# Attention and a routed expert layer: expert tiles of 256 entries, with the up weights as the stationary operand

## The chip, the cores and the metric

One Trainium2 chip; the kernel runs on one of its cores. The metric is the device time in microseconds (us); lower is better. Times are the median of several executions, and one further execution was recorded by the profiler. The engines are TensorE (PE; its weight loads are listed as PEld), VectorE (DVE), ScalarE (ACT), GpSimd (POOL) and SyncE (SP), which only issues DMAs here.

## The reference

```python
x = L0_attn_x                                    # (16, 512, 256) float32
x = x + attention(layernorm(x))                  # 16 heads of 16, two score entries masked
n = layernorm(x)
scores = (n @ router_w.T + router_b) / max(temperature, 0.1)   # 8 experts
gates = sinkhorn(scores, 3 iterations)           # per batch, over experts and tokens
vals, idx = top_k(gates, 2); w = vals / (sum(vals) + 1e-8)
g = relu(n @ wg[e]); p = n @ wp[e]               # 256 -> 512, for each expert e
y = (g * p) @ wo[e]                              # 512 -> 256
x = x + n + sum over the two chosen experts of w * y
```

8192 tokens choose two of eight experts each: 16384 entries (token, expert, weight). The reference computes every expert for every token; the kernel computes only the chosen ones.

## The kernel before

The kernel has two stages. In the attention stage it walks over 16 batches of 512 tokens in 64 units each; a table (MISC) and a planner (route_places, all_jobs) say in which unit each projection, transpose and step of the router stands on each engine. For each group of batches the router's result goes out by indirect DMA from GpSimd ("scatter", L1243) into a list in DRAM, slots_scratch: a region for each expert, an entry being 8 bytes, the token's row and its weight. The normalized rows go to xn_scratch, and out receives x + n.

The expert stage takes these lists in tiles of 128 entries of one expert. As each expert's list is padded up to full tiles, 135 tiles are always computed. VectorE works out, on one partition, a table of 135 columns: where each tile's list begins and which expert it has (L1115 to L1135). The up weights wg and wp of all experts were loaded during attention, 256 KB of each in every batch (L1418), and stay in SBUF (wgs, wps). wo, 4 MB, is loaded when attention is over (L1439), into the place of the attention operands ("stacks" in the profile).

For tile i, with a ring of five buffers (RING):

- SyncE, load_meta: waits until y_added counts the adds of tiles 0 to i-5, reads the table, and loads the tile's 128 list entries (meta).
- GpSimd, gather (L1310): waits for these entries, and gathers the 128 rows of xn_scratch by them. It does so two tiles ahead (AHEAD): in step i it issues gather i+2 and then the add of tile i-1.
- TensorE, tile: g = rows x wg (L603, two matmuls of 512 columns, with the turned rows stationary), the transposes of the earlier tile's hidden rows (L611), p = rows x wp (L603), the transposes of the next tile's gathered rows (L596), and down of the earlier tile (L618, four matmuls of 256 columns).
- ScalarE: relu of g (L812) and the copy of the turned hidden rows (L656). VectorE: g * p (L1154), the copy of the turned gathered rows (L1140), and the product with the entries' weights (L1147), which sets y_read.
- GpSimd, add (L1317): waits for y_read and until the add before it has landed (y_added), and adds the 128 rows to out by an indirect DMA that accumulates.

A float32 matmul is two passes in the profile, each with its own weight load; a transpose is one. Each engine works through its own instructions in order, and each DMA counts its semaphore up by 16 when it has landed.

The lines that tie the three together:

```python
wait_apart(sp, y_added, 16 * (i - (RING - 1)))       # load_meta, L1452
wait_apart(pool, meta_loaded[r], 16 * (rounds + 1))  # gather, L1308
wait_apart(pool, y_added, 16 * i)                    # add, L1316
```

Of the kernel before, what the change touches and what calls it, by code (L numbers as in the profile page):

```python
# [65 lines left out]
ROUTE_EVACS = {"col_turn": "dve", "col_spread": "dve", "col_sums": "act", "ranks": "dve"}  # L66
# [14 lines left out]
def route_places():  # L81


    at = {"dve": {}, "act": {}, "pe": {}, "pool": {}}
    free = 0
    for n, (first, count, gap) in enumerate(ROUTE_GROUPS):
        u = max(UNITS_A_BATCH * (first + count + 1) + 13, free)
        for eng, name, it in ROUTE_STEPS:
# [4 lines left out]
        at["pool"][u] = [(n, "scatter", 0)]  # L93
        free = u + 1
    return at
# [43 lines left out]
def build(nc, x, Wq, bq, Wk, bk, Wv, bv, Wo, router_w, router_b, temperature, wg, wp, wo, out, dbg=None):  # L139
# [17 lines left out]
    TOP = 2  # L157
    GT = 4 * TT
    REGION = B * N + P
    MIN_TILES = TOP * B * N // P  # L160
    NT = (TOP * B * N + NE * (P - 1)) // P
    IOTAS = 7
    RING = 5
    FT = FF // P
    assert NT % RING == 0 and B == BATCHES and UNITS == UNITS_A_BATCH
# [3 lines left out]
    with ExitStack() as ctx:  # L169
# [86 lines left out]
        kk = sb("kk", [1, J], F32)  # L256
        ti = sb("ti", [1, NT], F32)
        cmp1 = o32[0:1, :].rearrange("p (e j) -> p e j", e=NE)
        free1 = parts[0:1, :, :, :, :].rearrange("p a b c n -> p (a b c n)").bitcast(F32)
        cmp2 = free1[:, 0:NT * NE].rearrange("p (t e) -> p t e", e=NE)  # L260
        cmp3 = free1[:, NT * NE:2 * NT * NE].rearrange("p (t e) -> p t e", e=NE)
        tiles = sb("tiles", [1, 2, NE], F32)
        tabf = sb("tabf", [1, 3, NT], F32)
        tabu = sb("tabu", [1, 2, NT], U32)
        count1 = sb("count1", [1, NE], F32)
# [4 lines left out]
        wgs = sb("wgs", [P, NE * KT, FF], F32)  # L270
        wps = sb("wps", [P, NE * KT, FF], F32)
        wos = stacks[:, :, :, :].rearrange("p a h n -> p (a h n)").bitcast(F32).rearrange("p (f e) -> p f e", e=E)

        gsb, hsb = xc[:, 0, :], xc[:, 1, :]
        hT = attc[:, 0, :].rearrange("p (f n) -> p f n", f=FT)
        tinT = attc[:, 1, 0:KT * P].rearrange("p (k n) -> p k n", k=KT)
        tin = prob[:, 0, 0:4, :].rearrange("p j (a e) -> p (j a) e", a=2)
        ysb = prob[:, 1, 0:4, :].rearrange("p j (a e) -> p (j a) e", a=2)
        meta = sb("meta", [P, RING, 2], U32)

        slots_d = nc.dram_tensor("slots_scratch", (NE * REGION + (NT - MIN_TILES + 1) * P, 2), U32, kind="Internal").ap()

# [48 lines left out]
        dve_chain = sem("dve_chain")  # L333
# [9 lines left out]
        up_loaded = sem("up_loaded")  # L343
# [6 lines left out]
        hT_full, hT_read = sem("hT_full"), sem("hT_read")  # L350
# [45 lines left out]
        def _(pe):  # L396
# [85 lines left out]
            def route(n, name, it):  # L482
# [20 lines left out]
                elif name == "ranks":  # L503

                    pe.wait_ge(sel_set, n + 1)
                    mm(o[:, 0:nt * NE], lower[:, :], chosen[:, 0:nt, :])
                    last = mm(o[:, GT * NE:(GT + nt) * NE], ones[:, :], chosen[:, 0:nt, :])
                last.then_inc(job_full[bank], 1)
# [80 lines left out]
            tile_g, tile_p, tile_hT, tile_y, tile_t = s1[:, 0, :], s1[:, 1, :], s2[:, 0, :], s2[:, 1, 0:E], s1[:, 2, 0:KT * P]  # L589

            def turn_in(i, r, rounds):

                pe.wait_ge(tin_loaded[r], 16 * (rounds + 1))
                wait(pe, tinT_read, i)
                for e in range(KT):
                    last = nc.tensor.transpose(tile_t[:, e * P:(e + 1) * P], tin[:, r, e * P:(e + 1) * P], ident[:, :])  # L596
                last.then_inc(tinT_full, 1)

            def up(i, w, o, expert, full, read):
                pe.wait_ge(tinT_read, i + 1)  # L600
                wait(pe, read, i)
                for e in range(KT):
                    last = nc.tensor.matmul(o, tinT[:, e, :], w[:, bass.ds(expert * KT + e, 1), :],  # L603
                                            start=e == 0, stop=e == KT - 1)
                last.then_inc(full, 1)

            def turn_hidden(i):
                pe.wait_ge(h_set, i + 1)
                wait(pe, hT_read, i)
                for f in range(FT):  # L610
                    last = nc.tensor.transpose(tile_hT[:, f * P:(f + 1) * P], hsb[:, f * P:(f + 1) * P], ident[:, :])  # L611
                last.then_inc(hT_full, 1)

            def down(i, expert):
                pe.wait_ge(hT_read, i + 1)
                wait(pe, y_read, i)
                for f in range(FT):
                    last = nc.tensor.matmul(tile_y, hT[:, f, :], wos[:, bass.ds(expert * FT + f, 1), :],  # L618
                                            start=f == 0, stop=f == FT - 1)
                last.then_inc(y_full, 1)  # L620

            def tile(i, r, rounds, first=False, last=False, nothing_in=False):
                if not last:
                    expert = pe.value_load(tabu[0:1, 1, bass.ds(i, 1)], min_val=0, max_val=NE - 1)
                if not first:
                    earlier = pe.value_load(tabu[0:1, 1, bass.ds(i - 1, 1)], min_val=0, max_val=NE - 1)
                if not last:
                    up(i, wgs, tile_g, expert, g_full, g_read)
                if not first:
                    turn_hidden(i - 1)  # L630
                if not last:
                    up(i, wps, tile_p, expert, p_full, h_set)
                    if not nothing_in:
                        turn_in(i + 1, (r + 1) % RING, rounds + (r + 1) // RING)
                if not first:
                    down(i - 1, earlier)

            pe.wait_ge(table_set, 1)
            pe.wait_ge(up_loaded, 16 * 2 * B)
            turn_in(0, 0, 0)  # L640
            tile(0, 0, 0, first=True)
            pe.wait_ge(down_loaded, 16)
            for r in range(1, RING):
                tile(r, r, 0)
            with pe.Fori(1, NT // RING - 1) as j:
                for r in range(RING):
                    tile(j * RING + r, r, j)
            for r in range(RING):
                tile(NT - RING + r, r, NT // RING - 1, nothing_in=r == RING - 1)
            tile(NT, 0, NT // RING, last=True)  # L650
# [3 lines left out]
        def _(act):  # L654
# [152 lines left out]
            def tile(i, first=False, last=False):  # L807
                if not last:
                    act.wait_ge(g_full, i + 1)

                    wait(act, h_set, i)
                    nc.scalar.activation(gsb[:, :], s1[:, 0, :], ACT.Relu).then_inc(g_read, 1)  # L812
                if not first:
                    act.wait_ge(hT_full, i)

                    wait(act, y_full, i - 1)
                    copy(hT[:, :, :], s2[:, 0, :].rearrange("p (f n) -> p f n", f=FT)).then_inc(hT_read, 1)

            tile(0, first=True)
            tile(1)  # L820
            with act.Fori(2, NT) as i:
                tile(i)
            tile(NT, last=True)
# [3 lines left out]
        def _(dve):  # L827
# [108 lines left out]
            def slots(n):  # L936
# [18 lines left out]
                wait_emptied(dve, key)  # L955

            def route(n, name, it):
# [52 lines left out]
                elif name == "values":  # L1010
# [6 lines left out]
                       red1.unsqueeze(1).broadcast_to([P, TOP, nt]), ALU.mult).then_inc(entry_set, 1)  # L1017
                elif name == "positions":
# [17 lines left out]
            def body(b):  # L1036
                for step in range(GROUPS):
                    for s in range(STEP):
# [31 lines left out]
                        for name, arg, of in to_empty.get(u, ()):  # L1070
# [4 lines left out]
                            elif name == "ranks":  # L1075
                                slots(of)
                            else:
# [28 lines left out]
            count = [0]  # L1106

            def link(ins):

                count[0] += 1  # L1110
                ins.then_inc(dve_chain, 1)
                dve.wait_ge(dve_chain, count[0])


            nc.vector.tensor_copy(padu[:, :], next_slot[0:1, :]).then_inc(pads_set, 1)  # L1115

            n_e = count1[:, :]
            link(tt(n_e, next_slot[0:1, :], regoff[0:1, :], ALU.subtract))
            link(tt(cmp1, n_e.unsqueeze(2).broadcast_to([1, NE, J]), kk[:, :].unsqueeze(1).broadcast_to([1, NE, J]),
                    ALU.is_gt))  # L1120
            link(red(tiles[:, 0, :], cmp1, AX_X, ALU.add))
            link(nc.vector.tensor_tensor_scan(tiles[:, 1, :], ones[0:1, 0:NE], tiles[:, 0, :], 0.0, ALU.mult, ALU.add))
            over_e = [1, NT, NE]
            link(tt(cmp2, ti[:, :].unsqueeze(2).broadcast_to(over_e), tiles[:, 1, :].unsqueeze(1).broadcast_to(over_e),
                    ALU.is_ge))
            link(tt(cmp3, cmp2, tiles[:, 0, :].unsqueeze(1).broadcast_to(over_e), ALU.mult))
            link(red(tabf[:, 0, :], cmp2, AX_X, ALU.add))
            link(red(tabf[:, 1, :], cmp3, AX_X, ALU.add))
            link(tt(tabf[:, 1, :], ti[:, :], tabf[:, 1, :], ALU.subtract))
# [358 lines left out]
```

## Time and profile before

| | us |
|---|---|
| median of 3 runs | 2205.7 |
| lowest and highest run | 2203.32, 2208.42 |
| profiled execution | 2207.18 |
| its span | 2205.4 |
| DMA traffic | 135.93 MB, mean 62 GB/s |

The span runs from the first to the last instruction of the profiled execution. The attention stage lasts to about 1303 us of it, then come the last batch's routing, the last scatters and the table, and from 1391 us the expert stage. In the profile's rows a line like L1317 is that of the code above; names of tiles are those of the buffers in which they lie: prob holds the gathered rows and the products for the add, attc the turned rows, xc the results g and g * p, and s stands for all of the PSUM tensors s1 and s2.

### The profile page before, as it was taken

How to read it: one execution, taken by the hardware profiler on the slowest of the kernel's cores; microseconds unless marked ns; L12 is line 12 of the kernel's file. 1: busy time of each engine (PE TensorE's matmuls, PEld its weight loads, DVE VectorE, ACT ScalarE, POOL GpSimd, SP SyncE). 2: the span in 40 equal slices, each digit the busy share in tenths (PEclk: the TensorE clock that was granted, in tenths of full speed). 3: DMA queues.
4: the chain of work that ended last, by engine and by line, in shares of the span. 5: the costliest groups of instructions: out<-in, count | busy, mean ns of one | idle time of the engine just before them, and what ended most of it. 6: DMA issues, size and time to landing. Idle time of an engine off the chain costs nothing.

```text
span 2205.4 us, 32969 instructions
## 1 busy us (share of the span) xinstructions
PE 1988.3 (90%) x9452; PEld 1044.6 (47%) x9453; DVE 1136.3 (52%) x2340; ACT 923.8 (42%) x1744; POOL 798.4 (36%) x951
## 2 busy tenths in 40 slices
PE   5899999998999998999999542699999999999997
PEld 2344444444444444444443222366666666666664
DVE  3777777677777678777777232222222222222222
ACT  2566666565666565665665320112111121111211
POOL 2223322232544124442313422344444444444443
PEclk7999999999999999999999775799999999999999
DMA  3222222222222122222212103122322323222232
GB/s 84 71 73 82 89 84 74 74 73 73 76 90 82 66 76 73 87 69 83 74 65 75 30 1 95 27 46 43 46 45 44 47 43 47 44 44 46 43 48 34
DMA packets 160043, 135.93 MB, mean 62 GB/s; under 512 B 45928, under 2 KB 151520, under 8 KB 159936
## 3 DMA queue, kind: packets, MB, share of 16 engines
q1 hardware_dynamic: 129920, 99.05, 14.3%
q0 software_dynamic: 30016, 35.55, 10.4%
q8 instruction: 56, 0.92, 0.2%
q14 instruction: 51, 0.42, 0.1%
HBM read 48.39 MB, written 34.88 MB: 38 GB/s over the span
## 4 chain that ended last, share of the span: by engine, by line
PE 81%; ACT 6%; issue 4%; DVE 3%; POOL 3%; SPq 1%; DMA 1%; ACTq 0%; DVEq 0%; POOLq 0%
PE s L603 21%; PE s L398 17%; PE misc L398 14%; PE s L618 11%; PE pv L398 10%; PE s L611 3%; ACT prob L748 2%; POOL slots_scratch L1243 2%; PE misc L455 1%; PE s L596 1%; ACT o L656 1%; PE misc L459 1%; SPq L1380 1%; DVE mx L1031 1%; PE misc L470 1%
## 5 line engine op out<-in xcount | busy, mean ns | idle before, releaser
L1031 DVE TENSOR_REDUCE mx<-s 128x1 f32<-128x512 f32 x1024 | 680.8, 686 | 306.1 <-PE s L398 294.1
L748 ACT ACTIVATE prob<-s 128x512 f32<-128x512 f32 x1024 | 595.8, 601 | 466.7 <-PE s L398 465.2
L398 PE MATMUL s<-stacks 101*128 101x512 bf16 (+1 forms) x2048 | 605.0, 387 | 46.9 <-ACT prob L748 15.9
L1317 POOL DMA_INDIRECT out<-prob,meta x135 | 213.7, 1583 | 413.8 <-DVE prob L1147 396.9
L812 ACT ACTIVATE xc<-s 128x512 f32<-128x512 f32 x135 | 80.6, 597 | 669.7 <-PE s L603 669.7
L398 PEld LDWEIGHTS s<-stacks 101*128 101x128 bf16 (+1 forms) x2048 | 190.9, 100 | 304.8 <-ACT prob L748 87.8
L1154 DVE TENSOR_TENSOR xc<-xc,s 128x512 f32<-128x512 f32 x135 | 92.9, 688 | 454.0 <-PE s L603 454.0
L398 PE MATMUL pv<-prob,vau 128*32 128x512 f32 x2048 | 275.7, 611 | 0.0
L603 PE MATMUL s<-wgs,attc 128*128 x540 | 258.1, 600 | 1.8 <-DVE attc L1140 1.6
L618 PE MATMUL s<-stacks,attc 128*128 x1080 | 255.6, 379 | 0.8 <-ACT attc L656 0.8
L603 PE MATMUL s<-wps,attc 128*128 x540 | 255.0, 595 | 0.0
L1198 POOL TENSOR_TENSOR rest<-qk,parts 128x512 f32<-128x512 f32 x63 | 75.1, 1192 | 431.2 <-ACT parts L687 415.1
L618 PEld LDWEIGHTS s<-stacks,attc 128*128 128x128 f32 x1080 | 194.7, 190 | 22.4 <-issue 1.5
L1243 POOL DMA_INDIRECT slots_scratch<-entry,sidx x128 | 126.8, 991 | 116.3 <-DVE sidx L1023 77.6
L1310 POOL DMA_INDIRECT prob<-xn_scratch,meta x135 | 132.1, 978 | 51.2 <-issue 42.1
L603 PEld LDWEIGHTS s<-wgs,attc 128*128 128x128 f32 x540 | 100.9, 191 | 81.2 <-issue 75.5
L1147 DVE TENSOR_SCALAR prob<-s,meta 128x256 f32<-128x256 f32 x135 | 65.3, 484 | 139.3 <-PE s L618 137.2
L1229 POOL CAST mxparts<-mx 128x16 bf16<-128x16 f32 x64 | 13.4, 210 | 317.8 <-DVE mx L1031 317.7
L603 PEld LDWEIGHTS s<-wps,attc 128*128 128x128 f32 x540 | 92.6, 191 | 66.1 <-issue 66.1
L611 PEld LDWEIGHTS s<-ident,xc 128*128 128x128 f32 x540 | 67.6, 141 | 70.7 <-issue 70.6
L398 PE MATMUL misc<-xc,wqT 128*128 128x256 f32 (+1 forms) x252 | 89.3, 439 | 9.6 <-ACT xc L656 5.9
L398 PEld LDWEIGHTS pv<-prob,vau 128*32 128x32 f32 x2048 | 40.5, 108 | 93.9 <-issue 55.0
(166 smaller groups left out, 1880.5 us busy)
## 6 DMA issues: line engine op xcount, KB each, us to landing
stacks<-parts SPq DMA_DIRECT2D x768, 64.0 KB
xin<-in_L_attn_x SPq DMA_DIRECT2D x16, 512.0 KB, 4.2
xres<-in_L_attn_x SPq DMA_DIRECT2D x16, 512.0 KB, 4.0
xn_scratch<-xn SPq DMA_DIRECT2D x16, 512.0 KB, 3.0
out<-xres SPq DMA_DIRECT2D x16, 512.0 KB
wgs<-in_L_ffn_wg SPq DMA_DIRECT2D x16, 256.0 KB, 2.8
wps<-in_L_ffn_wp SPq DMA_DIRECT2D x16, 256.0 KB, 2.9
stacks<-in_L_ffn_wo SPq DMA_DIRECT2D x1, 4096.0 KB, 15.6
```

Of the source, the lines that this page charges most:

```text
L398: return nc.tensor.matmul(o, l, r, start=start, stop=stop)
L603: last = nc.tensor.matmul(o, tinT[:, e, :], w[:, bass.ds(expert * KT + e, 1), :], start=e == 0, stop=e == KT - 1)
L611: last = nc.tensor.transpose(tile_hT[:, f * P:(f + 1) * P], hsb[:, f * P:(f + 1) * P], ident[:, :])
L618: last = nc.tensor.matmul(tile_y, hT[:, f, :], wos[:, bass.ds(expert * FT + f, 1), :], start=f == 0, stop=f == FT - 1)
L748: nc.scalar.activation(prob[:, t % 2, u % GH, :], s2[:, u % 2, :], ACT.Exp).then_inc(exp_done, 1)
L812: nc.scalar.activation(gsb[:, :], s1[:, 0, :], ACT.Relu).then_inc(g_read, 1)
L1031: nc.vector.tensor_reduce(mx[:, g % 2, s % TT, s // TT:s // TT + 1], s1[:, s1_bank(g * STEP + s), :], AX_X, ALU.max)\
L1154: tt(hsb[:, :], gsb[:, :], s1[:, 1, :], ALU.mult).then_inc(h_set, 1)
L1198: nc.gpsimd.tensor_tensor(left, value, hi, ALU.subtract).then_inc(step_sem, 1)
L1243: nc.gpsimd.indirect_dma_start(slots_d, bass.IndirectOffsetOnAxis(ap=sidx[:, c, t:t + 1], axis=0), entry[:, c, t, :], None).then_inc(entry ...
L1310: nc.gpsimd.indirect_dma_start(tin[:, r, :], None, xn_d, bass.IndirectOffsetOnAxis(ap=meta[:, r, 0:1], axis=0))\
L1317: nc.gpsimd.indirect_dma_start(out, bass.IndirectOffsetOnAxis(ap=meta[:, r, 0:1], axis=0), ysb[:, r, :], None, compute_op=ALU.add).then_in ...
```

## The change

A tile has 256 entries in place of 128, so that there are 71 in place of 135 (16384 + 8 x 255, divided by 256). In the up matmuls the weights are stationary, 128 x 128 at a time, and the turned rows of 256 entries move; the result is already turned for the down matmul, and the transposes of the hidden rows are left out. wg and wp are no longer kept in SBUF: each tile loads the two matrices of its expert, 512 KB each, from DRAM into a ring of four (load_up). wo has its own buffer, filled during attention, 256 KB a batch. All rings of the expert stage have four buffers. The list of a tile, its gather and its add cover 256 entries; gather and add are issued as two indirect DMAs of 128 rows each, and each add waits until the one before it has landed. TensorE's tile is g and p of the first half of the hidden columns, the transposes of the next tile's rows, down of the earlier tile, g and p of the second half. ScalarE takes the relu of each half and the copy of the turned rows, VectorE the product of each half and the product with the weights.

The table of tiles is worked out with the tiles on the partitions, on 128 x 1 to 128 x 256 elements, right behind the last group's positions; TensorE turns its two columns into rows. The 8 KB of entries that pad the end of the lists go out as one DMA.

```diff
+EXPERTS, TOP, TILE = 8, 2, 256
+TILES = (ENTRIES + EXPERTS * (TILE - 1)) // TILE
 ...
-    RING = 5
+    HT = TILE // P
+    RING = 4
+    LOOPS = TILES // RING - 2
 ...
-        wgs = sb("wgs", [P, NE * KT, FF], F32)
-        wps = sb("wps", [P, NE * KT, FF], F32)
-        wos = stacks[:, :, :, :].rearrange(...)
+        wup = sb("wup", [P, RING, 2, KT, FF], F32)
+        wos = sb("wos", [P, NE * FT, E], F32)
 ...
+            def up(i, r, which, o, half, full, read):
+                wait(pe, read, 2 * i + half - 1)
+                for f in range(2 * half, 2 * half + 2):
+                    for k in range(KT):
+                        last = nc.tensor.matmul(o[half][:, f % 2 * TILE:(f % 2 + 1) * TILE],
+                                                wup[:, r % RING, which, k, f * P:(f + 1) * P],
+                                                tinT[:, r % 2, k, :], start=k == 0, stop=k == KT - 1)
+                last.then_inc(full, 1)
+
+            def down(i, r, expert):
+                pe.wait_ge(h_set, 2 * i + 2)
+                wait(pe, y_read, i)
+                for h in range(HT):
+                    for f in range(FT):
+                        last = nc.tensor.matmul(psum_y[:, h, :], hid[:, r % 2, f, h * P:(h + 1) * P],
+                                                wos[:, bass.ds(expert * FT + f, 1), :], start=f == 0, stop=f == FT - 1)
+                last.then_inc(y_full, 1)
 ...
+            def tile(i, r, rounds, first=False, nothing_in=False):
+                if not first:
+                    earlier = expert_of(i - 1)
                 pe.wait_ge(tinT_read, i + 1)
+                pe.wait_ge(up_loaded[r], 16 * 2 * (rounds + 1))
+                up(i, r, 0, psum_g, 0, g_full, g_read)
+                up(i, r, 1, psum_p, 0, p_full, h_set)
+                if not nothing_in:
+                    turn_in(i + 1, (r + 1) % RING, rounds + (r + 1) // RING)
                 if not first:
+                    down(i - 1, r - 1, earlier)
+                up(i, r, 0, psum_g, 1, g_full, g_read)
+                up(i, r, 1, psum_p, 1, p_full, h_set)
 ...
             def gather(i, r, rounds):
                 wait_apart(pool, meta_loaded[r], 16 * (rounds + 1))
                 wait_apart(pool, tinT_full, i - (RING - 1))
-                nc.gpsimd.indirect_dma_start(tin[:, r, :], None, xn_d, ...).then_inc(tin_loaded[r], 16)
+                for h in range(HT):
+                    nc.gpsimd.indirect_dma_start(tin[:, r, h, :], None, xn_d, ...).then_inc(tin_loaded[r], 16)
 
             def add(i, r):
                 wait_apart(pool, y_read, i + 1)
-                wait_apart(pool, y_added, 16 * i)
-                nc.gpsimd.indirect_dma_start(out, ..., ysb[:, r, :], None, compute_op=ALU.add).then_inc(y_added, 16)
+                for h in range(HT):
+                    wait_apart(pool, y_added, 16 * (HT * i + h))
+                    nc.gpsimd.indirect_dma_start(out, ..., ysb[:, r, h, :], None, compute_op=ALU.add).then_inc(y_added, 16)
 ...
-                    for dst, w in ((wgs, wg), (wps, wp)):
-                        sp.dma_start(dst[:, b:b + 1, :], ...).then_inc(up_loaded, 16)
+                    some = slice(b * NE * FT // B, (b + 1) * NE * FT // B)
+                    sp.dma_start(wos[:, some, :], ...).then_inc(down_loaded, 16)
 ...
+            def load_up(i, r):
+                wait_apart(sp, p_full, 2 * (i - (RING - 1)))
+                expert = sp.value_load(tabu[0:1, 0, bass.ds(i, 1)], min_val=0, max_val=NE - 1)
+                for which, w in enumerate((wg, wp)):
+                    sp.dma_start(wup[:, r, which, :, :], ...).then_inc(up_loaded[r], 16)
+
             def load_meta(i, r):
-                wait_apart(sp, y_added, 16 * (i - (RING - 1)))
+                wait_apart(sp, y_added, 16 * HT * (i - (RING - 1)))
 ...
-                sp.dma_start(meta[:, r, :], slots_d[bass.ds(slot, P), :]).then_inc(meta_loaded[r], 16)
+                    sp.dma_start(meta[:, r, :, :], slots_d[bass.ds(slot, TILE), :].rearrange("(h p) c -> p h c", p=P))\
+                        .then_inc(meta_loaded[r], 16)
```

On GpSimd, in the loop over the tiles, one step before the change: the gather two tiles ahead, then the add of the earlier tile (prob is the buffer of both).

```order
L367 ISA [waits meta_loaded2]
L1310 DMA prob<-xn_scratch,meta 128x256 [waits tinT_full]
L367 ISA [waits y_read]
L1317 DMA out<-prob,meta 8320x256 [waits y_added]
L1310 DMA prob<-xn_scratch,meta 128x256 [waits meta_loaded3,tinT_full]
```

The same place after the change; parts now holds the gathered rows.

```order
L1336 DMA parts<-xn_scratch,meta 128x256 [waits meta_loaded1,tinT_full]
L1336 DMA parts<-xn_scratch,meta 128x256
L378 REGISTER_ALU
L378 ISA [waits y_read]
L1345 DMA out<-prob,meta 8320x256 [waits y_added]
L378 ISA
L1345 DMA out<-prob,meta 8320x256 [waits y_added]
```

Gather and add have each become two, and the second add has a wait of its own.

On SyncE, one tile of the loop before the change: the wait, the read of the table, the load of the list.

```order
L1453 ISA [waits y_added]
L1453 TENSOR_LOAD tabu
L1453 ISA x2
L1454 ISA
L1454 DMA meta<-slots_scratch 128x2
```

The same place after the change:

```order
L1489 ISA [waits y_added]
L1489 TENSOR_LOAD tabu
L1489 ISA x2
L1491 ISA
L1491 DMA meta<-slots_scratch 128x2x2
L378 REGISTER_ALU
L1480 ISA [waits p_full]
L1480 TENSOR_LOAD tabu
L1480 ISA x2
L1482 ISA
L1482 DMA wup<-in_L_ffn_wg 128x2x512
L1482 DMA wup<-in_L_ffn_wp 128x2x512
```

The two weight loads of a tile stand behind its list, and the next tile's list behind them.

## Rows read from the trace of the kernel before

**Rows 1.** The page: busy time, share of the span, instructions.

```profile
PE 1988.3 (90%) x9452; PEld 1044.6 (47%) x9453; DVE 1136.3 (52%) x2340; ACT 923.8 (42%) x1744; POOL 798.4 (36%) x951
```

**Rows 2.** Windows: stretch and length, busy time by engine, granted clock, DMA share.

```profile
424.50:428.20 3.70, 1.94 (x14) 1.29 (x14) 0.69 (x1) 1.67 (x5) 0.00 (x0) 0.92 0.00 0
428.20:434.50 6.30, 6.22 (x20) 2.72 (x20) 1.97 (x4) 1.22 (x3) 0.00 (x0) 0.50 0.28 88
1402.80:1404.00 1.20, 1.20 (x3) 0.59 (x2) 0.00 (x0) 0.05 (x1) 0.00 (x0) 0.57 0.00 0
1412.00:2194.00 782.00, 781.01 (x2937) 478.62 (x2935) 200.51 (x399) 148.52 (x267) 340.37 (x265) 1.00 0.30 45
```

**Rows 3.** The chain that ended last, in the expert stage: start, length, what.

```profile
1701.35 1.72 PE s L603 x4
1703.07 0.22 PE s L596 x2
1703.29 1.73 PE s L618 x8
...
1706.73 0.44 PE s L611 x4
```

**Rows 4.** Timeline, expert stage: start, length, engine, instruction, [idle before <- releaser].

```profile
1700.82 1.58 POOL L1317 DMA_INDIRECT out<-prob,meta  x1 [3.37 <-DVE prob L1147]
...
1705.15 0.48 DVE L1147 TENSOR_SCALAR prob<-s,meta 128x256 f32<-128x256 f32 x1 [1.02 <-PE s L618]
...
1705.51 6.27 SPq L1454 DMA_DIRECT2D meta<-slots_scratch  x2
...
1706.64 1.59 POOL L1317 DMA_INDIRECT out<-prob,meta  x1 [2.95 <-DVE prob L1147]
```

**Rows 5.** DMA issues of the whole span: count, KB each, us to landing.

```profile
xin<-in_L_attn_x SPq DMA_DIRECT2D x16, 512.0 KB, 4.2
...
stacks<-in_L_ffn_wo SPq DMA_DIRECT2D x1, 4096.0 KB, 15.6
...
meta<-slots_scratch SPq DMA_DIRECT2D x135, 1.0 KB, 1.7
prob<-xn_scratch,meta POOLq DMA_INDIRECT x135, 2.8
out<-prob,meta POOLq DMA_INDIRECT x135, 3.8
...
slots_scratch<-padrow SPq DMA_DIRECT2D x16, 1.0 KB, 4.8
```

**Rows 6.** SyncE's wait events in 1704 to 1706: count, ns, first and last start.

```profile
L374 SPq EVENT_SEMAPHORE  x1: 17/17/17, 1704.6 to 1704.6; - x1
```

**Rows 7.** Timeline, the last two adds.

```profile
2191.67 1.55 POOL L1317 DMA_INDIRECT out<-prob,meta  x1 [4.03 <-DVE prob L1147]
...
2196.28 1.55 POOL L1317 DMA_INDIRECT out<-prob,meta  x1 [3.06 <-DMA out<-prob,meta]
```

**Rows 8.** The chain that ended last, ahead of the first tile.

```profile
1386.15 4.71 DMA slots_scratch<-entry,sidx
...
1391.62 1.75 DMA meta<-slots_scratch
```

**Rows 9.** Timeline, pads, table, first gathers, first matmuls.

```profile
1376.69 8.05 SPq L1444 DMA_DIRECT2D slots_scratch<-padrow  x8
...
1384.64 0.22 DVE L1135 CAST tabu<-tabf 1x135 uint32<-1x135 f32 x1
...
1394.19 1.00 POOL L1310 DMA_INDIRECT prob<-xn_scratch,meta  x1 [7.08 <-DMA meta<-slots_scratch]
1395.49 0.95 POOL L1310 DMA_INDIRECT prob<-xn_scratch,meta  x1 [0.30 <-issue]
...
1398.44 3.78 PE L603 MATMUL s<-wgs,attc 128*128 x4 [0.61 <-DVE attc L1140]
```

**Rows 10.** Groups in 1450 to 2150: busy us, mean ns; idle before.

```profile
L1154 DVE TENSOR_TENSOR xc<-xc,s 128x512 f32<-128x512 f32 x120 | 82.5, 688 | 399.6 <-PE s L603 399.6
```

More of the change, by code:

```diff
@@ L507, in route @@
                     last = mm(o[:, GT * NE:(GT + nt) * NE], ones[:, :], chosen[:, 0:nt, :])
+                elif name == "table_rows":
+                    pe.wait_ge(tile_col_set, 1)
+                    for row in range(2):
+                        last = mm(o[0:1, row * P:(row + 1) * P], tile_col[:, row:row + 1], ident[:, :])
                 last.then_inc(job_full[bank], 1)
@@ L594, in turn_in @@
                 wait(pe, tinT_read, i)
-                for e in range(KT):
-                    last = nc.tensor.transpose(tile_t[:, e * P:(e + 1) * P], tin[:, r, e * P:(e + 1) * P], ident[:, :])
+                for k in range(KT):
+                    for h in range(HT):
+                        last = nc.tensor.transpose(psum_t[:, k, h * P:(h + 1) * P], tin[:, r, h, k * P:(k + 1) * P],
+                                                   ident[:, :])
                 last.then_inc(tinT_full, 1)
-            def up(i, w, o, expert, full, read):
-                pe.wait_ge(tinT_read, i + 1)
[L601 to L620, printed above, removed]
@@ L622, in tile @@
-            def tile(i, r, rounds, first=False, last=False, nothing_in=False):
-                if not last:
-                    expert = pe.value_load(tabu[0:1, 1, bass.ds(i, 1)], min_val=0, max_val=NE - 1)
-                if not first:
[L626 to L636, printed above, removed]
+            def up(i, r, which, o, half, full, read):
+                wait(pe, read, 2 * i + half - 1)
+                for f in range(2 * half, 2 * half + 2):
+                    for k in range(KT):
+                        last = nc.tensor.matmul(o[half][:, f % 2 * TILE:(f % 2 + 1) * TILE],
+                                                wup[:, r % RING, which, k, f * P:(f + 1) * P],
+                                                tinT[:, r % 2, k, :], start=k == 0, stop=k == KT - 1)
+                last.then_inc(full, 1)
@@ L650, in _ @@
-            tile(NT, 0, NT // RING, last=True)
+            for i in range((LOOPS + 1) * RING, TILES):
+                tile(i, i % RING, i // RING, nothing_in=i == TILES - 1)
+            down(TILES - 1, TILES - 1, expert_of(TILES - 1))
         @block.scalar
@@ L805, in _, with turn_out, gate_half, tile @@
                 body(b)
[L807 to L823, printed above, removed]
+            def turn_out(i, r):
+                act.wait_ge(tinT_full, i + 1)
+                copy(tinT[:, r % 2, :, :], s1[:, 2, :].rearrange("p (k n) -> p k n", k=KT)).then_inc(tinT_read, 1)
+            def gate_half(i, half):
+                act.wait_ge(g_full, 2 * i + half + 1)
+                wait(act, h_set, 2 * i + half - 1)
+                nc.scalar.activation(gs[:, half, :], s1[:, half, :], ACT.Relu).then_inc(g_read, 1)
+            def tile(i, r, nothing_in=False):
+                gate_half(i, 0)
+                if not nothing_in:
+                    turn_out(i + 1, r + 1)
+                gate_half(i, 1)
+            turn_out(0, 0)
+            for r in range(RING):
+                tile(r, r)
+            with act.Fori(1, LOOPS + 1) as j:
+                for r in range(RING):
+                    tile(j * RING + r, r)
+            for i in range((LOOPS + 1) * RING, TILES):
+                tile(i, i % RING, nothing_in=i == TILES - 1)
         @block.vector
@@ L1121, in _ @@
[L1121 to L1127, printed above, removed]
@@ L1157, in tile @@
+            def tile(i, r, first=False):
+                hidden(i, r, 0)
                 if not first:
                     scale_out(i - 1, (r - 1) % RING)
-            turn_out(0)
-            tile(0, 0, first=True)
-            for r in range(1, RING):
-                tile(r, r)
-            with dve.Fori(1, NT // RING - 1) as j:
+                hidden(i, r, 1)
+            for r in range(RING):
+                tile(r, r, first=r == 0)
+            with dve.Fori(1, LOOPS + 1) as j:
                 for r in range(RING):
```

215 lines of the change are left out of this document (122 added, 93 removed).

## The prediction

> **What bounds the kernel now.** I read the page's head first, then the busy time by stage, then one period of the last stage piece by piece. TensorE is busy 90% of the span [rows 1]. In the expert stage, 1412 to 2194 us, it is busy 781.01 of 782 us at granted clock 1.00, its upper level of 2.4 GHz [rows 2]: nothing ends last there but TensorE itself. The chain shows one tile of 128 entries: four passes for g (1.72), four transposes of the hidden rows (0.44), four passes for p (1.72), two transposes of the gathered rows (0.22), eight passes down (1.73), together 5.82 us [rows 3], and 135 tiles give 786 us. A pass of 512 columns costs 0.43 us, one of 256 columns 0.216, a transpose 0.11.
>
> Beside it runs a loop through GpSimd, SyncE and the DMA engines. GpSimd issues the add of one tile at 1700.82, then the gather, and the next add at 1706.64, after waiting 2.95 us for VectorE's product, which ended at 1705.63 [rows 4]. An add lands 3.8 us after its issue, a gather 2.8, an entry list ("meta") 1.7 [rows 5]. SyncE sees the add landed at 1704.6 [rows 6] and issues the next entry list at 1705.51 [rows 4], 0.9 later. With five buffers the list of tile i waits for the add of tile i-5, while the last add that GpSimd issues ahead of gather i is that of tile i-4. So the loop gather, add, landing, list, gather has two tiles for itself, 11.6 us, and needs 1.3 + 3.8 + 0.9 + 2.6 = 8.6. It is hidden.
>
> **TensorE after the change.** A tile has 256 entries. With the weights stationary, g and p take 2 x 4 x 2 matmuls, 32 passes of 256 columns; down takes 16 more; the gathered rows 4 transposes. The eight passes down of before have this shape (stationary 128x128, moving 256) and run at 0.216 each with their weight loads hidden [rows 3]. So 48 x 0.216 + 0.44 = 10.8 us, against 11.64 for two tiles now: the transposes of the hidden rows are gone. Tiles fall from 135 to 71, of more padding: 71 x 10.8 = 767, against 786. TensorE's own gain is 19 us.
>
> **The loop after the change.** The ring is 4. The list of tile i now waits until all of tile i-4 is added, and that is the add which GpSimd issues just ahead of gather i: the slack of one tile is gone, the gather waits for its own neighbour to land. And each add is now two, the second waiting for the first to land. One turn, in order:
> - gather, first half to second half: 1.3 (1394.19 to 1395.49 [rows 9]), and as much again to the add;
> - add, first half to second: 4.61, as at the end of the kernel, where one add waits for the other's landing (2191.67 to 2196.28 [rows 7]);
> - second half to landing: 3.8 [rows 5];
> - SyncE's wait to list issued: 0.9 [rows 4, 6];
> - list issued to gather issued: 2.57 (1391.62 [rows 8] to 1394.19 [rows 9]).
>
> The sum is 2.54 + 4.61 + 3.8 + 0.9 + 2.57 = 14.4 us for a tile, against TensorE's 10.8. Behind the waiting gather on GpSimd stands the next add, and behind the waiting list on SyncE the weight loads of the same tile. TensorE will wait some 3.9 us in every tile, ahead of the four transposes of gathered rows. VectorE and ScalarE have three instructions of 512 elements each (0.69 on VectorE [rows 10]) and stay hidden. The product for the add is ready in time: gather landed (1.3 + 2.8), transposes 0.44, down 3.45, product 0.84, issue 1.0 is 9.8 us, where the next gather and its add come 17 us on.
>
> **Two costs that the trace doesn't show.** The list is now 256 pieces of 8 bytes. The nearest row is the list of 128 at 1.7; below it is no change, above it as much again as a load of 512 KB takes over the list (4.2 - 1.7 = 2.5) [rows 5]. I take 0.1. The two weight loads of a tile, 1 MB, are issued right behind the list, at some 1.3 and 1.7 us after it. By 4.2 us for 512 KB, and (15.6 - 4.2) / 7 = 1.6 for each further 512 KB [rows 5], they have landed by about 7 us after the list. The first add half is issued at 2.57 + 2.54 = 5.1 and moves its data after 1.6 of issuing: the overlap is small with it, nearly whole with the gathers, for which there is slack. Below nothing (the loads are through), above the whole 3.3 us of 1 MB. I take 0.2. The turn is then 14.7, its bounds 14.4 and 18.
>
> The issuing engine doesn't keep them apart, by the Trainium skill (DMA: Bandwidth & Descriptors, Issuing engines are not separate DMA queues): transfers of SyncE and GpSimd run on the same 16 DMA engines and interleave. That speaks for the upper bound; no row here has such a load beside a gather. The same page (Anatomy of one DMA) fits a transfer from GpSimd as about 2.0 us plus its bytes at 436 GB/s, which is 2.3 for the 128 KB of an add half; by that as an estimate the turn would be 11.7 and the time about 2232. The row has 3.8 for the same transfer, so the trace disagrees and decides.
>
> **Start and end.** Ahead of the expert stage I book nothing. The table's steps move, but the last scatters hide them before and after: the table is ready at 1384.86 [rows 9] and the scatters land at 1390.86 [rows 8], a cover of 6 us. The padding of the lists is thinner covered: its eight stores go out from 1376.69 to 1384.7 [rows 9] and land 4.8 us after issue [rows 5], at about 1389.2; with twice the pieces they could end up to some 3 us past the scatters, or not at all; I take nothing. In the attention stage one 256 KB load a batch replaces two, all beside TensorE. With 1391.62 kept for the first list, the second gather half lands at 1395.49 + 2.8 = 1398.3; before, the first matmul came 1.4 after the landing (1394.19 + 2.8 = 1397.0, to 1398.44 [rows 9]), now 0.44 more for two transposes at half clock and 0.18 for the larger copy: 1400.3. The clock was 1.2 GHz until about 1403.8 (0.57 on average in 1402.8 to 1404 [rows 2]). Tile 0 has 7.35 us of work, 1.75 done by then: over at 1409.4. Down of tile 0 ends 7.35 later, at 1416.8, its first add goes out at 1418.6 (0.84 + 1.0), and gather 4 at 1418.6 + 4.61 + 3.8 + 0.9 + 2.57 = 1430.5, already bound by the loop. Gather 70 is 66 turns on: 1430.5 + 66 x 14.7 = 2400.7. Then 2.54 and seven steps of 4.61 through the last four tiles' eight add halves (34.8), landing 3.8, and 5.3 as now from there to the end of the span (2205.4 - 2196.28 - 3.8): 43.9. Span 2444.6. The profiled execution took 1.8 more than its span and was 1.5 above the median of the runs, so 2445.
>
> **Rivals.**
> 1. TensorE stays the bound, because an add's landing or the list comes sooner than I chain them. For it: TensorE never waits for this loop now. Against: the waits are on the last add itself. 1403.8 + 767 - 1.75, then product, two adds, landing and end (0.84 + 1.0 + 4.61 + 3.8 + 5.3 = 15.6): 2185, faster. It decides if the turn is below 10.8 us, 3.6 less than its rows sum to.
> 2. The weight loads do stand in the turn's way with all their 3.3 us: turn 18.0, span 1430.5 + 66 x 18 + 43.9 = 2662, time 2663. For it: each MB starts inside the turn, and the gathers' traffic behind it is ahead of the add's. Against: the instants above.
> 3. The clock falls. It fell to 0.50 for 6.3 us after a stretch of 3.7 us in which TensorE was busy for 1.94 [rows 2], and a wait of 3.9 in each tile is like it. One such fall costs 3.15 us of work: 10.8 + 3.15 = 13.95, still within 14.7, so nothing. Two in a turn make 17.1: 1400 + 71 x 17.1 + 16, about 2630.
>
> **Chances.** Forecast 0.80, rival 1 0.07, rival 2 0.10, rival 3 0.03. The forecast's own range is a turn from 14.2 to 16.0: 2411 to 2530. I give 2400 to 2530; nearly all outside lies with the rivals. A measurement here tells 0.2% from no change: faster 0.08, within 0.2% 0.01, slower 0.91.
>
> **What would show it.** Right: TensorE busy about 75% in the expert stage, with a wait of near 4 us for the gather in each tile; the gather waiting for the list, the second add half for the first one's landing; adds of one tile 4.6 apart; 14.7 us a tile; passes of the weights at 0.216. Wrong: no wait ahead of the transposes; a landing of an add far from 3.8; TensorE's passes with 0.43 in them.

## The result and the profile after

The changed kernel takes 2450.48 us (median of 4 runs, 2447.55 to 2451.85) against 2204.9 for the kernel before (4 runs): ratio 1.1105, 95% interval 1.109 to 1.1121, 11% slower. The forecast was 2445, slower. The profiled execution has a span of 2448.2 us.

The waits of GpSimd, TensorE and SyncE in 1500 to 2300 us, from the expert stage of the changed kernel. Columns: who, which operation, waited for what, us in total, times, longest.

```profile
POOL parts L1336 <- DMA meta<-slots_scratch: 228.4, 39, 6.0
...
POOL out L1345 <- DMA out<-prob,meta: 159.0, 52, 3.2
PE s L615 <- DMA parts<-xn_scratch,meta: 152.4, 54, 5.0
POOL parts L1336 <- issue: 107.6, 69, 6.8
```

```profile
SPq L385 <- DMA out<-prob,meta: 621.3, 54, 13.6
```

These are one chain. TensorE waits in front of the transposes of gathered rows (L615) in each of the 54 tiles, 2.8 us on average; the gather (L1336) waits for its list, the list for the adds, the second half of an add (L1345) for the first. In 39 of the 54 tiles the profile names the list as what the gather waited for; in the others it names nothing ("issue"), as at 1818.18 below, though the wait is as long and follows a list in the same way. Before, TensorE was busy for all but 1 us of this stage ([rows 2]).

One turn of the chain, timeline of the changed kernel (start, length, engine, instruction, [idle before <- releaser]):

```profile
1815.38 0.38 SPq L1491 DMA_DIRECT2D meta<-slots_scratch  x1
...
1818.18 1.01 POOL L1336 DMA_INDIRECT parts<-xn_scratch,meta  x1 [5.88 <-issue]
1819.49 0.97 POOL L1336 DMA_INDIRECT parts<-xn_scratch,meta  x1 [0.30 <-issue]
1820.76 1.63 POOL L1345 DMA_INDIRECT out<-prob,meta  x1 [0.30 <-issue]
1822.62 1.12 PE L615 MATMUL s<-ident,parts 128*128 128x128 f32 x4 [4.96 <-DMA parts<-xn_scratch,meta]
1823.53 5.41 PE L633 MATMUL pv<-wos,qk 128*128 x16
1825.44 1.60 POOL L1345 DMA_INDIRECT out<-prob,meta  x1 [3.05 <-DMA out<-prob,meta]
...
1830.25 0.38 SPq L1491 DMA_DIRECT2D meta<-slots_scratch  x1
...
1832.95 1.01 POOL L1336 DMA_INDIRECT parts<-xn_scratch,meta  x1 [5.90 <-DMA meta<-slots_scratch]
```

Read from gather to gather: 1818.18 to the first add half 2.58, to the second 4.68, to the next list 4.81, to the next gather 2.70, together 14.77 us. The row of gather 4 is at 1435.43, that of gather 70 at 2405.35: 66 turns of 14.70 on average. The forecast was 14.7.

The expert stage as a window (columns as in [rows 2]) and the DMA issues (as in [rows 5]) of the changed kernel:

```profile
1412.00:2194.00 782.00, 641.78 (x2794) 544.21 (x2792) 111.61 (x162) 96.79 (x162) 272.35 (x210) 0.92 0.43 105
```

```profile
wup<-in_L_ffn_wg SPq DMA_DIRECT2D x71, 512.0 KB, 3.9
wup<-in_L_ffn_wp SPq DMA_DIRECT2D x71, 512.0 KB, 4.8
...
parts<-xn_scratch,meta POOLq DMA_INDIRECT x142, 3.9
out<-prob,meta POOLq DMA_INDIRECT x142, 3.8
...
meta<-slots_scratch SPq DMA_DIRECT2D x71, 2.0 KB, 1.8
...
slots_scratch<-padrow SPq DMA_DIRECT2D x8, 2.0 KB, 6.6
```

TensorE is busy 82% of the window, not 100 as in [rows 2], and the granted clock has fallen to 0.92. In the turn above it fell in the wait of 4.96 us, which began at 1817.66, and rose behind it (the last but two figure in these windows):

```profile
1821.00:1822.00 1.00, 0.00 (x0) 0.00 (x0) 0.00 (x0) 0.00 (x0) 1.00 (x1) 0.50 0.73 244
1827.40:1828.80 1.40, 1.40 (x9) 1.22 (x8) 0.00 (x0) 0.00 (x0) 0.00 (x0) 1.00 0.85 90
```

The sixteen passes down took 5.41 us instead of the 3.62 of the next tile. The gathers land in 3.9 instead of 2.8, beside the weights; the adds, which are in the chain, in 3.8 as before.

### The profile page after: what moved, and what is told of

Same layout as the page of the kernel before. It is cut to its first block, busy times and chain, and to the rows that moved or that the text cites. A ratio compares the mean times of both kernels' runs of the same rounds, so it can differ in the third digit from the quotient of the medians.

```text
span 2448.2 us, 31701 instructions
## 1 busy us (share of the span) xinstructions
PE 2048.5 (84%) x10178; PEld 1282.7 (52%) x10179; DVE 1073.9 (44%) x2149; ACT 900.8 (37%) x1687; POOL 821.7 (34%) x966
## 4 chain that ended last, share of the span: by engine, by line
PE 43%; DMA 25%; issue 14%; POOL 7%; ACT 5%; DVE 3%; SPq 2%; POOLq 1%; ACTq 0%; DVEq 0%
DMA out<-prob,meta 19%; PE s L409 15%; PE misc L409 13%; PE pv L409 9%; DMA meta<-slots_scratch 5%; POOL parts L1336 4%; ACT prob L763 2%; POOL slots_scratch L1267 2%; SPq L1489 1%; PE misc L466 1%; ACT o L671 1%; PE s L623 1%; POOL out L1345 1%; DVE mx L1088 1%; PE misc L470 1%
## 5 line engine op out<-in xcount | busy, mean ns | idle before, releaser
L623 PE MATMUL s<-xin,wup 128*128 128x256 f32 x2272 | 504.3, 380 | 0.7 <-ACT xin L671 0.7
L623 PEld LDWEIGHTS s<-xin,wup 128*128 128x128 f32 x2272 | 433.0, 191 | 60.3 <-ACT xin L671 1.1
L633 PE MATMUL pv<-wos,qk 128*128 x1136 | 314.8, 440 | 0.9 <-DVE qk L1170 0.9
L1345 POOL DMA_INDIRECT out<-prob,meta x142 | 228.8, 1612 | 256.1 <-DMA out<-prob,meta 201.6
L1336 POOL DMA_INDIRECT parts<-xn_scratch,meta x142 | 140.2, 987 | 431.6 <-DMA meta<-slots_scratch 312.9
L1170 DVE TENSOR_TENSOR qk<-xc,s 128x512 f32<-128x512 f32 x142 | 97.6, 688 | 420.3 <-PE s L623 420.3
L633 PEld LDWEIGHTS pv<-wos,qk 128*128 128x128 f32 x1136 | 253.7, 229 | 43.9 <-issue 1.3
L1177 DVE TENSOR_TENSOR prob<-pv,meta 128x512 f32<-128x512 f32 x71 | 49.1, 692 | 489.2 <-PE pv L633 425.6
L615 PE MATMUL s<-ident,parts 128*128 128x128 f32 x284 | 57.0, 334 | 203.0 <-DMA parts<-xn_scratch,meta 203.0
L671 ACT ACTIVATE xin<-s 128x512 f32<-128x512 f32 x71 | 42.4, 598 | 345.4 <-PE s L615 345.4
L615 PEld LDWEIGHTS s<-ident,parts 128*128 128x128 f32 x284 | 36.7, 165 | 230.3 <-DMA parts<-xn_scratch,meta 203.1
L1253 POOL CAST mxparts<-mx 128x16 bf16<-128x16 f32 x64 | 13.6, 212 | 319.2 <-DVE mx L1088 319.2
```

The lines of the kernel that those rows point to most:

```text
L615: last = nc.tensor.transpose(psum_t[:, k, h * P:(h + 1) * P], tin[:, r, h, k * P:(k + 1) * P], ident[:, :])
L623: last = nc.tensor.matmul(o[half][:, f % 2 * TILE:(f % 2 + 1) * TILE], wup[:, r % RING, which, k, f * P:(f + 1) * P], tinT[:, r % 2, k, :] ...
L633: last = nc.tensor.matmul(psum_y[:, h, :], hid[:, r % 2, f, h * P:(h + 1) * P], wos[:, bass.ds(expert * FT + f, 1), :], start=f == 0, stop ...
L1170: tt(hid[:, r % 2, 2 * half:2 * half + 2, :], gs[:, half, :].rearrange("p (f n) -> p f n", f=2), s2[:, half, :].rearrange("p (f n) -> p f ...
L1336: nc.gpsimd.indirect_dma_start(tin[:, r, h, :], None, xn_d, bass.IndirectOffsetOnAxis(ap=meta[:, r, h, 0:1], axis=0))\
L1345: nc.gpsimd.indirect_dma_start(out, bass.IndirectOffsetOnAxis(ap=meta[:, r, h, 0:1], axis=0), ysb[:, r, h, :], None, compute_op=ALU.add).t ...
```

## The experiments

### Eight buffers for the lists

```diff
-        meta = sb("meta", [P, RING, HT, 2], U32)
+        meta = sb("meta", [P, META, HT, 2], U32)      # META = 8
 ...
-                wait_apart(sp, y_added, 16 * HT * (i - (RING - 1)))
+                wait_apart(sp, y_added, 16 * HT * (i - (META - 1)))
```

> The changed kernel with one thing more: the ring of list entries (meta) has eight buffers instead of four, and the loops take eight tiles instead of four; all other rings stay at four. Theory (a turn through the add's landing and the list sets the pace): the list is there long before its gather, and GpSimd's turn is gather 2.6 + first add half to second 4.7 + from there to the next gather 1.9 = 9.2 us, below TensorE's 10.8. TensorE is busy again for nearly all of the stage, with no wait ahead of the transposes: 66 turns of 10.8 for 14.7 take 257 us off 2450, so about 2190 to 2200, 0.4% to 1% below the kernel before. Rival 1 (the 1 MB of weights in each tile is the price, the list only shows it): the turn stays above 13 us, 2340 or more. Rival 2 (two add halves on GpSimd cost more than reckoned): 11.5 to 12.5 us a tile, 2240 to 2310.

Measured: 2187.66 us (2183.44 to 2192.09, 4 runs), ratio to before 0.9933, interval 0.9916 to 0.9951: the slowdown is gone, and the time is a little below the 2190 to 2200 expected. Window and chain of this kernel in the expert stage:

```profile
1424.00:2162.00 738.00, 738.00 (x3553) 649.92 (x3552) 141.16 (x205) 121.48 (x204) 351.10 (x270) 1.00 0.57 141
```

```profile
1793.22 6.91 PE s L626 x32
1800.12 0.44 PE s L618 x4
1800.56 3.46 PE pv L636 x16
```

A tile is 6.91 + 0.44 + 3.46 = 10.81 us and TensorE never waits. Another four buffers of 2 KB, with weights, gathers and adds unchanged, take 263 us off. Both rivals fall: the weights' 1 MB a tile and the two add halves are all still there, at a DMA share of 0.57. The DMA issues of this kernel tell one thing more:

```profile
parts<-xn_scratch,meta POOLq DMA_INDIRECT x142, 2.8
out<-prob,meta POOLq DMA_INDIRECT x142, 3.8
...
meta<-slots_scratch SPq DMA_DIRECT2D x71, 2.0 KB, 3.3
```

The gathers land in 2.8 although the weights come more often than in the changed kernel, since the loads now stand elsewhere in the turn: those of 1797.58 and 1798.06 go out between two pairs of gathers, 1.4 us ahead of a list (1799.48), which lands in 3.3 instead of 1.8, and 1.7 ahead of the second half of an add (1799.73), which lands in 3.8 all the same.

### The loop alone

> Control for the run beside it: the changed kernel with loops of eight tiles, and the ring of lists left at four. Theory: nothing changes but one jump in eight tiles instead of one in four; 14.7 us a turn, 2445 to 2455. If the length of the loop matters by itself, it shows here as more than 10 us.

The kernel is that of the first experiment with META = 4. Measured: 2433.72 us (one run), 17 below the changed kernel and outside what I expected. The turn in the loop is nearly the same, 14.75 us against 14.83 in the changed kernel (gathers 8 to 64), which over these 56 turns is 4 us. But eight tiles instead of four now stand in straight code ahead of the loop, and there a turn is 13.1 to 13.6: gather 4 to gather 8 takes 53.6 us, in the changed kernel 57.6. A further 3.6 us are the time of the first gather (1393.74 against 1397.30). They don't come from the loops: in this execution the last positions were ready 2.4 us sooner (1371.13 against 1373.55), and the scatters landed 1.1 us sooner. For the first experiment this means that about 246 of its 263 us are the lists', and the turns say the same: between gathers 4 and 70, 14.57 us with four lists and 10.80 with eight, times 66 is 249.

### The weight loads left out

```diff
-                pe.wait_ge(up_loaded[r], 16 * 2 * (rounds + 1))
+                pe.wait_ge(up_loaded[r], 16 * 2)
 ...
                 for r in range(RING):
                     load_meta(j * RING + r, r)
-                    load_up(j * RING + r, r)
 ...
```

> The changed kernel without the weight loads after the first four tiles: the later tiles multiply with the weights of the first four, so their results are not the reference's. Everything else, waits and lists included, stays. It measures what 1 MB of loads in each tile adds to the turn. Theory: at most 0.3 us, through the landing of the add or the list, so 14.4 to 14.7 a turn and 2430 to 2450; the gathers land in 2.8 again instead of 3.9. Rival (contention is a large part of the turn): below 13.7 a turn, 2380 or less.

With the load goes its wait for p_full and its read of the table on SyncE. Measured: 2443.84 us (one run). From gather 8 to gather 66 a turn is 14.75 us, with the loads 14.81. The gathers land in 2.8 again:

```profile
parts<-xn_scratch,meta POOLq DMA_INDIRECT x142, 2.8
out<-prob,meta POOLq DMA_INDIRECT x142, 3.8
```

So the load costs 0.06 us a turn at most, less than the 0.2 I booked: the changed kernel and the control above, both with the loads, differ by 0.08 in their turns. What it slows, the gathers, has slack.

### The slack taken out of the kernel before

```diff
-            AHEAD = 2
+            AHEAD = 3
```

> The kernel before with one constant changed: gathers are issued three tiles ahead instead of two (AHEAD = 3), with five buffers as before. The list of tile i waits for the add of tile i-5, and that is now the add issued just ahead of gather i: the slack of one tile is gone, as in the changed kernel, with no other part of the change. Theory: a turn of gather to add 1.3, landing 3.8, wait to list 0.9, list to gather 2.6 = 8.6 us for 128 entries against TensorE's 5.8, so some 130 x 2.8 = 365 us slower: 2540 to 2600. Rival (it is the two chained add halves alone that slow the changed kernel): at most a few us above 2205.

Measured: 2552.95 us (one run), 348 us above the kernel before. A turn is 8.58 us over a hundred tiles. Two turns of GpSimd in this kernel:

```profile
1811.73 0.98 POOL L1310 DMA_INDIRECT prob<-xn_scratch,meta  x1 [5.92 <-issue]
1813.01 1.58 POOL L1317 DMA_INDIRECT out<-prob,meta  x1 [0.30 <-issue]
1820.30 0.98 POOL L1310 DMA_INDIRECT prob<-xn_scratch,meta  x1 [5.70 <-DMA meta<-slots_scratch]
```

With one add a tile, small tiles and no weight loads, the missing slack of one tile alone makes the same chain the bound. To gather earlier is slower here: the gather then stands on GpSimd right behind the add whose landing frees its list's buffer.

### The loops written out, and what makes a turn 14.7 or 13.3

```diff
-    LOOPS = TILES // RING - 2
+    LOOPS = 0
 ...
-            with pool.Fori(1, LOOPS + 1) as j:        # and so on the other engines
+            for j in ():
 ...
```

> The changed kernel with the loops over tiles written out: every wait is then against a constant instead of a register. In the changed kernel a turn takes 14.7 us inside the loop and 13.3 in the seven tiles written out behind it: first to second add half 4.7 and 4.1, list to gather 2.7 and 2.1. Theory: the waits against registers, with the instruction set apart behind each, cost that. Then all turns take 13.3: 60 turns x 1.4 = 84 us less than 2450, 2360 to 2375. Rival: the last tiles are faster because the queues run empty there; then nothing changes, 2440 to 2455, with the last turns alone at 13.3.

Measured: 2352.71 us (one run), 98 below the changed kernel and 7 below the range expected. A turn is 13.39 us from gather 8 to gather 66. Over the 66 turns from gather 4 to gather 70 that is 86 us, as expected; most of the rest is the first gather, 7.7 us sooner (1389.58 against 1397.30), before any of these loops began. Since two things differ, the constant in the wait and a small instruction that the loop needs behind each wait against a register, the second was put back by itself:

```diff
             wait(eng, s, v)
-            if is_reg(v):
+            if is_reg(v) or apart[0]:        # set for GpSimd and SyncE in the expert stage
                 eng.sem_inc(passed, 1)
```

> The changed kernel with its loops over tiles written out, and behind each wait of GpSimd and SyncE in the expert stage the small semaphore instruction that the loop version needs behind a wait against a register (sem_inc of passed). It tells what makes a turn 14.7 us in the loop and 13.3 when written out. Theory A (the instruction apart between wait and DMA is the price): 14.3 to 14.7 a turn, 2420 to 2450. Theory B (the wait against a register is): 13.3 to 13.5 a turn, 2350 to 2365.

Measured: 2455.4 us (one run) and 14.78 us a turn, both a little above theory A: all of it is back. The adds of one tile, first written out, then with the instruction apart:

```profile
1832.31 1.63 POOL L1345 DMA_INDIRECT out<-prob,meta  x1 [0.30 <-issue]
1836.38 1.60 POOL L1345 DMA_INDIRECT out<-prob,meta  x1 [2.45 <-DMA out<-prob,meta]
```

```profile
1836.70 1.63 POOL L1347 DMA_INDIRECT out<-prob,meta  x1 [0.30 <-issue]
1841.42 1.60 POOL L1347 DMA_INDIRECT out<-prob,meta  x1 [3.09 <-DMA out<-prob,meta]
```

4.07 against 4.72 us, with the same landing of 3.8. In medians over the stage the semaphore instruction behind GpSimd's waits costs 0.57 us at the second add half (4.09 and 4.66) and 0.66 at the gather (list to gather 2.05 and 2.71), and SyncE pays 0.1 at the list. Theory A holds, theory B falls: with the instruction in both, a turn against constants takes 14.78 and one against registers 14.81.

It isn't any instruction that costs this. The chain of the written-out kernel has one at this place too, that of the wait itself, and the add of 1836.38 follows it by 0.22 us:

```profile
1836.15 0.02 POOLq L378
1836.16 0.22 issue
```

Why one semaphore instruction is followed by 0.22 us and another by 0.80 no run here shows.

### The start

```diff
-            for r in range(SPAN):
+            for r in range(RING):
+                load_meta(r, r)
+            for r in range(RING):
+                load_up(r, r)
+            for r in range(RING, SPAN):
                 load_meta(r, r)
                 load_up(r, r)
```

> The kernel with eight buffers for lists, and at the start the lists of the first four tiles are loaded ahead of the weights of the first four, instead of list and weights tile by tile. Theory: the second list and the first two gathers no longer stand behind 1 MB of weights; the first gather lands in 3 instead of 6 us and the first matmul comes some 2 to 3 us sooner, since the weights of tile 0 then go out 3 us later: 2184 to 2187. Rival: the weights of tile 0 become the last to arrive, nothing gained or 2 us lost, 2187 to 2190.

Measured: 2189.78 us (2182.97 to 2192.86, 4 runs), ratio 0.9933 (0.9909 to 0.9957). No gain: from the first list to the first up matmul 11.1 us (1392.54 to 1403.63), with list and weights tile by tile 11.2. The second half of the first gather landed after 4.3 us instead of 5.3. The rival holds; the matmul now waits for the weights:

```profile
1403.63 5.22 PE L626 MATMUL s<-xin,wup 128*128 128x256 f32 x16 [1.59 <-DMA wup<-in_L_ffn_wp]
```

Then the eight stores of padding were replaced by one DMA over all lists at the start:

```diff
+            sp.dma_start(slots_d.rearrange("(q n) c -> q (n c)", n=FILL),
+                         fill.rearrange("q i n c -> q (i n c)")).then_inc(beyond_placed, 16)
...
-            for e in range(NE):
-                slot = sp.value_load(padu[0:1, e:e + 1], ...)
-                    sp.dma_start(slots_d[bass.ds(slot, TILE), :]..., padrow...).then_inc(pad_placed, 16)
```

> As the kernel with the first lists ahead of the weights, and further: the padding entries are written over all of the lists at the start of the kernel, by one DMA of 68 rows of 8 KB, in place of eight stores of 256 entries of 8 bytes after the routing. Theory: those 2048 small pieces run beside the last eight scatters and hold up their landing, 10.4 us after the last issue against 4.7 in the kernel before; without them the first list goes out 5 to 6 us sooner: 2178 to 2182. Rival: the scatters land late for another reason (the piece of the router's work that is moved); no change, 2184 to 2190.

Measured: 2182.88 us (2181.36 to 2183.15, 4 runs), ratio 0.9906 (0.9889 to 0.9922). The chain between the last scatter and its landing, in the changed kernel and then in this one:

```profile
1383.51 10.39 DMA slots_scratch<-entry,sidx
```

```profile
1380.45 2.79 DMA slots_scratch<-entry,sidx
```

From the last positions to the first list 13.8 us, against 21.1 in the changed kernel (1373.55 to 1394.63) and 16.2 before. The changed kernel is the extreme: the last scatter landed after 7.8 to 10.4 us in the seven kernels with the eight stores of 256 entries, after 4.7 and 3.9 in the two with eight stores of 128, and after 2.8 here. The pieces of the padding had held up the scatters. The time, 2182.88, lies between the two ranges expected. Last, the weights of tile 0 were loaded ahead of the wait for the scatters:

> As the kernel with eight list buffers and padding written at the start, and the weights of tile 0 are loaded as soon as the table is there, ahead of the wait for the scatters; then the four lists, then the weights of tiles 1 to 3. In the run with the lists first, tile 0's first matmul waited for its weights, 10.9 us behind the first list. Theory: it then waits for its gather only, 8 to 9 us behind the list, and all comes 2 to 3 us sooner than with the padding at the start alone: 2179 to 2182, about 1.1% below the kernel before. Rival: the 1 MB beside the last scatters delays their landing by as much; 2182 to 2185.

Measured: 2185.28 us (2182.74 to 2187.66, 5 runs), ratio 0.9919 (0.9906 to 0.9933). The rival holds: the last scatter now lands after 5.53 us instead of 2.79, and nothing is won. From the last positions to the first up matmul it is 26.2 us, with the padding at the start alone 24.7. The best of these kernels is the one with the padding at the start, 0.9% faster than the kernel before; its interval overlaps with that of the eight lists alone, so of the two steps only that of the lists is beyond doubt in the time, the other in the chain.

## Why the prediction was right, and what was off in it

- **The bound moves to the chain gather, add, add, landing, list, gather.** Shown from both sides: the ring of lists alone takes it away (2187.66), and an earlier gather alone puts it into the kernel before (2552.95, turn 8.58; the sum from rows was 8.6).
- **The turn.** Forecast 14.7, of which 14.4 from rows; measured 14.70 over the 66 turns, 14.81 in the loop. Medians by step: gather to add 2.59 (2.54 forecast), first to second half about 4.7 (4.61), second half to list 4.73 (4.7), list to gather 2.71, in one place of the loop 2.81 (2.57).
- **The two costs I added** are mis-sized in one part. The weights cost 0.06 at most instead of 0.2, and the list of 256 pieces lands in 1.8, as reckoned 0.1 more. The rest of the 0.4 over the rows is up to 0.2 at each step of the loop, and four turns in straight code at 13.3 took some of it back.
- **TensorE's tile.** Forecast 10.8 us with passes of 0.216; 10.81 in the chain of the kernel with eight lists. Its gain of 19 us over the stage shows in no time of the changed kernel; the kernel with eight lists, in which TensorE is the bound again, is 17 us below the one before.
- **The wait** is where it was said, ahead of the transposes. Its size was forecast 3.9; the rows say 2.8 on average and 4.96 in the turn shown. TensorE's busy share is 82% instead of 75. Both for one reason, the clock: part of the work runs at half speed and fills the turn. In 1500 to 2300 TensorE is busy for 647.59 us at a granted clock of 0.92, 12.0 us a turn instead of 10.8, and 14.8 - 12.0 leaves the wait of 2.8. That is rival 3's mechanism, in the size that costs nothing. The forecast had it among the rivals, but left it out of the wait and of the busy share.
- **The start failed in one step.** I took the padding as covered by the scatters and the first list as not moved. The first list went out at 1394.63 instead of 1391.62, although the last positions were ready 1.9 us sooner, since the scatters landed after 10.4 us instead of 4.7. And gather 0 landed at 1404.5, not 1398.3: its second half, beside 1 MB of weights and more behind it, took 5.88 us. Add 0 came at 1424.48 for 1418.6. So a load of SyncE does cost a gather of GpSimd time here, and in the turns next to nothing. The Trainium skill (DMA: Bandwidth & Descriptors, Issuing engines are not separate DMA queues) states that the transfers of both interleave on the same DMA engines; the trace agrees, with 5.88 us for a gather that took 2.84 before.
- **Start to first turn, and the end**, gave about a third of these 5.9 us back: add 0 to gather 4 took 10.95 instead of 11.9, the end behind gather 70 42.85 instead of 43.9, both with waits in straight code. Span 2448.2 for 2444.6.
- **Rival 1**, 2185, has the time that the kernel with eight lists measures, 2187.66, but not its reason: there no landing and no list comes sooner than I chained them (3.8 and 3.3). The chain through them is off the path, and TensorE's 10.8 is what is left.

That the rows gave 14.4 and not less was in part luck. The row for two chained adds ([rows 7], 4.61) stands in straight code, where the changed kernel's adds are about 4.1 apart. The chain shows what it has in common with the loop: behind the landing stands an instruction of the wait, and 0.71 us behind that. First the end of the kernel before, then that of the changed kernel, where no such instruction stands:

```profile
2191.67 3.86 DMA out<-prob,meta
2195.53 0.03 issue
2195.55 0.02 POOLq L367
2195.57 0.71 issue
2196.28 1.55 POOL out L1317
```

```profile
2435.62 3.75 DMA out<-prob,meta
2439.37 0.27 issue
2439.63 1.55 POOL out L1345
```

The row for list to gather (1391.62 to 1394.19) is of the same kind, with 0.75 us behind such an instruction; the written-out kernel takes 2.05 there, not 2.57. The prediction knew of neither. Had its rows been 4.1 and 2.05, the sum would have been 1.0 us a turn short, by an estimate from these rows 68 us over 66 turns, and the forecast below its own range.

## What to carry to other kernels

When a ring gets shorter or its slots bigger, look for each buffer at which instruction frees it and which instruction in the same queue stands just ahead of its next user: where they are neighbours, the landing of one and the load for the other are paid in every turn, and they set the pace as soon as that turn is longer than the busiest engine's work on a tile. Small rings cost little to lengthen, here four more lists of 2 KB; give them more slots than the large ones. Price a chain of DMAs by the distance of starts in the trace, and keep in mind what stands between a wait and its DMA.

## What the runs showed of the hardware

- A semaphore instruction behind each wait of GpSimd, ahead of an indirect DMA, cost 0.57 us at the chained adds and 0.66 at the gather (medians, 14.78 against 13.39 us a turn). A wait against a register cost nothing beside one against a constant (14.81 and 14.78).
- With 2048 stores of 8 bytes beside the last scatters, the last of these landed 7.8 to 10.4 us behind its issue (seven kernels), with 1024 after 3.9 and 4.7 (two kernels), and with the padding written at the start after 2.8. With 1 MB of weights beside them in place of the stores it was 5.5.
- 1 MB of weights slows what is issued close to it, by where it stands and not by how often it comes: in turns of 14.8 us right behind the list it slows the gathers from 2.8 to 3.9 us; in turns of 10.8 with eight lists the gathers take 2.8 and the list 3.3 instead of 1.8. The adds took 3.8 in every kernel (medians), also those issued 1.7 us behind the loads.
